# A graph layer: index lists in transfers of 16 chunks, twelve and seven source columns loaded row by row

**Profile.** One profiled execution on the slowest core, in us unless ns is written; L12 is line 12 of the kernel. 1 busy time (PEld: TensorE's weight loads), 2 busy tenths in 40 slices (PEclk: granted clock), 3 DMA queues, 4 the chain that ended last, 5 costly groups with the idle time before them and its releaser, 6 DMA issues.

```text
span 910.0 us, 27255 instructions
## 1 busy us (share of the span) xinstructions
PE 848.2 (93%) x7462; PEld 759.3 (83%) x7462; DVE 600.6 (66%) x2556; ACT 229.5 (25%) x505; POOL 678.4 (75%) x709
## 2 busy tenths in 40 slices
PE   1499999999999999999999999999999999998754
PEld 1388988899888888988988889888998889997753
DVE  6956676766776676767667667676677667675322
ACT  1312222122222222212312122221222222222221
POOL 7777777777777777777777777777777777777772
PEclk9799999999999999999999999999999999999775
DMA  9333333333333343333433333333333343333221
GB/s 215 88 77 93 81 95 90 89 99 82 96 95 81 95 98 82 96 83 94 98 83 96 98 82 95 80 97 99 80 97 86 93 98 81 95 96 81 53 43 21
DMA packets 84916, 81.54 MB, mean 90 GB/s; under 512 B 60918, under 2 KB 60918, under 8 KB 84760
## 3 DMA queue, kind: packets, MB, share of 16 engines
q0 software_dynamic: 22432, 34.46, 18.1%
q1 hardware_dynamic: 47028, 39.73, 15.6%
q10 hardware_dynamic: 15300, 5.56, 2.6%
HBM read 77.28 MB, written 2.40 MB: 88 GB/s over the span
## 4 chain that ended last, share of the span: by engine, by line
PE 77%; POOL 10%; issue 5%; DVE 5%; ACTq 1%; DMA 1%; ACT 0%; DVEq 0%; POOLq 0%
PE side_ps L865 38%; PE ep L843 16%; PE win_ps L875 12%; POOL x_src L387 10%; PE tp L830 8%; PE node_ps L884 1%; PE node_ps L891 1%; ACTq L469 1%; PE win_ps L851 1%; DVE left L561 1%; DVE left L557 1%; DMA x_rows<-in_x 1%; DVE pieces L559 0%; DVE hots L613 0%; DVE pieces L563 0%
## 5 line engine op out<-in xcount | busy, mean ns | idle before, releaser
L387 POOL DMA_INDIRECT x_src<-in_x,src_idx x701 | 677.7, 967 | 214.7 <-issue 210.1
L865 PE MATMUL side_ps<-pieces,hots 128*128 128x288 bf16 (+1 forms) x3234 | 428.0, 287 | 0.3 <-DVE hots L613 0.3
L865 PEld LDWEIGHTS side_ps<-pieces,hots 128*128 128x128 bf16 (+1 forms) x3234 | 316.9, 98 | 74.5 <-DVE hots L613 0.5
L613 DVE TENSOR_SCALAR hots<-side_off 128x256 bf16<-128x256 int16 (+1 forms) x1617 | 257.9, 247 | 26.8 <-PE side_ps L865 24.6
L428 ACT ACTIVATE attr_t<-tp 96x512 f32<-96x512 f32 x196 | 105.5, 587 | 487.1 <-PE tp L830 287.6
L843 PE MATMUL ep<-w_edge_t,attr_t 97*128 97x96 f32 x1564 | 194.3, 278 | 18.6 <-DVE msg L646 17.8
L843 PEld LDWEIGHTS ep<-w_edge_t,attr_t 97*128 97x128 f32 x1564 | 187.1, 195 | 25.6 <-issue 19.3
L875 PE MATMUL win_ps<-onehot,msg 128*96 128x96 f32 x1564 | 155.4, 255 | 2.7 <-ACT msg L437 2.7
L875 PEld LDWEIGHTS win_ps<-onehot,msg 128*96 128x96 f32 x1564 | 150.7, 171 | 5.2 <-ACT msg L437 2.9
L682 DVE TENSOR_TENSOR sums_t<-sums_t,win_ps 96x96 f32 x98 | 24.6, 251 | 192.4 <-PE win_ps L875 188.7
L646 DVE TENSOR_TENSOR msg<-ep,x_src 128x384 f32<-128x384 f32 x196 | 99.1, 539 | 23.9 <-DMA x_src<-in_x,src_idx 19.9
(11 more groups left out here) (61 smaller groups left out, 202.5 us busy)
## 6 DMA issues: line engine op xcount, KB each, us to landing
attr<-in_edge_attr SPq DMA_DIRECT2D x97, 384.0 KB
x_row<-in_x SPq DMA_DIRECT2D x1280, 0.4 KB
x_src<-in_x,src_idx POOLq DMA_INDIRECT x701, 2.4
x_act<-in_x ACTq DMA_DIRECT2D x640, 0.4 KB
x_rows<-in_x ACTq DMA_DIRECT2D x4, 576.0 KB, 9.8
out<-y ACTq DMA_DIRECT2D x48, 48.0 KB
src_idx<-in_src SPq DMA_DIRECT2D x97, 4.0 KB
dst_idx<-in_dst SPq DMA_DIRECT2D x97, 4.0 KB
```

The costliest lines, as they stand in the source:

```text
L387: nc.gpsimd.indirect_dma_start(out=x_src[0:pc, s, k, :], out_offset=None, in_=x, in_offset=bass.IndirectOffsetOnAxis(ap=src_idx[s][0:pc, k ...
L613: nc.vector.tensor_scalar(hots[0:at, b, :, :], side_off[i % 2][0:at, :, :], float(P * b), None, ALU.is_equal).then_inc(hot_made, 1)
L865: last = nc.tensor.matmul(side_ps[:, c, 0:PIECES * F], hots[0:at, b, c, :], pieces[0:at, b, :, :], start=(b == 0), stop=(b == XT))
```

**Starting point.**

| | before |
|---|---|
| median of 3 runs | 915.3 us (913.68 to 918.29) |
| profiled execution | 911.93 us |
| its span | 910.0 us |
| PE busy | 848.2 us (93%) |
| POOL busy | 678.4 us (75%) |
| DVE busy | 600.6 us (66%) |
| ACT busy | 229.5 us (25%) |

**Reference program.**

```python
# x: (6250, 96) f32; src, dst: (100000,) i32, sorted by dst; edge_attr: (100000, 96) f32
def layer(x, src, dst, edge_attr, W_edge, b_edge, eps, W1, b1, W2, b2):
    ea = edge_attr @ W_edge.T + b_edge
    msg = relu(x[src] + ea)
    aggr = segment_sum(msg, dst, num_segments=6250)
    h = (1.0 + eps) * x + aggr
    h = relu(h @ W1.T + b1)
    return h @ W2.T + b2

out = layernorm(x + layer(x, src, dst, ...), axis=-1)
```

**Change tried.** The indices of all chunks get a place of their own in SBUF and come in nine transfers for each list: chunk 0; chunks 1 to 5; five transfers of 16 chunks; chunks 86 to 96; and the last chunk. SyncE loads 12 columns row by row in place of 10 (64 rows first, then 16 for a chunk), ScalarE 7 in place of 5 (32 rows before its loop, then 10 for a chunk). VectorE makes the one-hot blocks that are used behind a chunk's projection one step earlier, and offsets the side indices ahead of the normalization. In the last chunk ScalarE applies ReLU ahead of the root and the store of the node tile. ScalarE's test of the flag is turned around, with the two branches exchanged.

```diff
--- before.py
+++ after.py
@@ -16,15 +16,17 @@
 HALF = 4
 W = 96
 SLOTS = 6
+INDEX_CUTS = (0, 1, 6, 22, 38, 54, 70, 86)
 TAKEN = 2
 PAIRS = 33
 PIECES = 3
-ROW_TILES = 10
-ROWS_FIRST = 48
-ROWS_EACH = 14
+ROW_TILES = 12
+ROWS_FIRST = 64
+ROWS_EACH = 16
 ROWS_READ = 16
-ACT_TILES = 5
-ACT_ROWS = 8
+ACT_TILES = 7
+ACT_FIRST = 32
+ACT_EACH = 10
 BATCH = 7
 LN_EPS = 1e-5
 
@@ -88,12 +90,12 @@
 
     act_rowed = []
     for q in range(ACT_TILES):
-        c = P * (q + 1) // ACT_ROWS + 2
+        c = (P * (q + 1) - ACT_FIRST) // ACT_EACH + 2
         while c in pair_of or c in row_tile_of:
             c += 1
         act_rowed.append(c)
     act_tile_of = {t: q for q, t in enumerate(act_rowed)}
-    assert len(act_tile_of) == ACT_TILES and max(act_rowed) < LAST and P % ACT_ROWS == 0
+    assert len(act_tile_of) == ACT_TILES and max(act_rowed) < LAST
 
     def shape_of(t):
 
@@ -105,6 +107,10 @@
             return KL
         return K - TAKEN if t in pair_of else (K - 1 if t in row_tile_of or t in act_tile_of else K)
 
+    def batch_of(t):
+
+        return len(INDEX_CUTS) if t == LAST else sum(1 for low in INDEX_CUTS if low <= t) - 1
+
     def uses(t):
 
         return t // SLOTS + 1
@@ -148,8 +154,8 @@
         def sem(name):
             return ctx.enter_context(nc.semaphore(name))
 
-        src_idx = [sb(f"src_idx{s}", [P, K], I32) for s in range(SLOTS)]
-        dst_idx = [sb(f"dst_idx{s}", [P, K], I32) for s in range(SLOTS)]
+        src_idx = sb("src_idx", [P, CHUNKS, K], I32)
+        dst_idx = sb("dst_idx", [P, CHUNKS, K], I32)
         attr = [sb(f"attr{s}", [P, K, F]) for s in range(SLOTS)]
         x_src = sb("x_src", [P, SLOTS, K, F])
         row_src = [sb(f"row_src{m}", [1, P], I32) for m in range(2)]
@@ -218,8 +224,8 @@
         mlp = node_ps[:, P:P + F]
         col_f = node_ps[:, 2 * P:2 * P + W]
 
-        src_loaded = [sem(f"src_loaded{s}") for s in range(SLOTS)]
-        dst_loaded = [sem(f"dst_loaded{s}") for s in range(SLOTS)]
+        src_loaded = [sem(f"src_loaded{b}") for b in range(len(INDEX_CUTS) + 1)]
+        dst_loaded = [sem(f"dst_loaded{b}") for b in range(len(INDEX_CUTS) + 1)]
         attr_loaded = [sem(f"attr_loaded{s}") for s in range(SLOTS)]
         gathered = [sem(f"gathered{s}") for s in range(SLOTS)]
         last_gathered = sem("last_gathered")
@@ -291,19 +297,20 @@
 
         @block.sync
         def _(sp):
-            def load_src(t):
+            def load_indices(of, to, loaded, b):
+
+                if b < len(INDEX_CUTS):
+                    low, high = (INDEX_CUTS + (FULL,))[b:b + 2]
+                    sp.dma_start(to[:, low:high, :],
+                                 of[low * CHUNK:high * CHUNK].rearrange("(c p k) -> p c k", p=P, k=K)
+                                 ).then_inc(loaded[b], 16)
+                else:
+                    sp.dma_start(to[0:PL, LAST, 0:KL], of[FULL * CHUNK:E].rearrange("(p k) -> p k", k=KL)
+                                 ).then_inc(loaded[b], 16)
+
+            def load_attr(t):
 
                 s, (pc, kc) = t % SLOTS, shape_of(t)
-                sp.dma_start(src_idx[s][0:pc, 0:kc],
-                             src[bass.ds(t * CHUNK, pc * kc)].rearrange("(p k) -> p k", k=kc)
-                             ).then_inc(src_loaded[s], 16)
-
-            def load_rest(t):
-
-                s, (pc, kc) = t % SLOTS, shape_of(t)
-                sp.dma_start(dst_idx[s][0:pc, 0:kc],
-                             dst[bass.ds(t * CHUNK, pc * kc)].rearrange("(p k) -> p k", k=kc)
-                             ).then_inc(dst_loaded[s], 16)
                 sp.dma_start(attr[s][0:pc, 0:kc, :],
                              edge_attr[bass.ds(t * CHUNK, pc * kc), :].rearrange("(p k) f -> p k f", k=kc)
                              ).then_inc(attr_loaded[s], 16)
@@ -336,18 +343,21 @@
                     if p == P - 1 and q + 2 < ROW_TILES:
                         load_row_src(q + 2)
 
-            load_src(0)
+            load_indices(src, src_idx, src_loaded, 0)
             sp.wait_ge(src_loaded[0], 16)
-            load_rest(0)
-            for t in range(1, SLOTS):
-                load_src(t)
-            load_rest(1)
+            load_attr(0)
+            load_indices(dst, dst_idx, dst_loaded, 0)
+            load_indices(src, src_idx, src_loaded, 1)
+            load_indices(dst, dst_idx, dst_loaded, 1)
+            load_attr(1)
             for q in range(2):
                 load_row_src(q)
             for j in range(PARTS):
                 sp.wait_ge(x_loaded[j], 16)
             for t in range(2, SLOTS):
-                load_rest(t)
+                load_attr(t)
+            load_indices(src, src_idx, src_loaded, 2)
+            load_indices(dst, dst_idx, dst_loaded, 2)
             for q in range(ACT_TILES):
                 first = act_rowed[q] * CHUNK + K - 1
                 with nc.allow_non_contiguous_dma(reason="a column of a chunk's sources as one row"):
@@ -357,13 +367,11 @@
             load_rows(0, ROWS_FIRST)
             for t in range(SLOTS, CHUNKS):
                 u = t - SLOTS
-                sp.wait_ge(gathered[t % SLOTS], gathered_by(u))
-                if u in pair_of:
-                    sp.wait_ge(side_taken, pair_of[u] + 1)
-                load_src(t)
                 sp.wait_ge(turned, 2 * u + 2)
-                sp.wait_ge(dst_taken, u + 1)
-                load_rest(t)
+                load_attr(t)
+                if t in INDEX_CUTS:
+                    load_indices(src, src_idx, src_loaded, INDEX_CUTS.index(t) + 1)
+                    load_indices(dst, dst_idx, dst_loaded, INDEX_CUTS.index(t) + 1)
                 load_rows(ROWS_FIRST + u * ROWS_EACH, ROWS_FIRST + u * ROWS_EACH + ROWS_EACH)
             sp.wait_ge(y_ready, TILES)
             sp.dma_start(out[XT * P + SPREAD:N, :], y[XT % 2][SPREAD:XREST, :]).then_inc(end_stored, 16)
@@ -381,12 +389,13 @@
                 s, pc = t % SLOTS, shape_of(t)[0]
                 if t >= SLOTS:
                     pool.wait_ge(added, 2 * (t - SLOTS) + 2)
-                pool.wait_ge(src_loaded[s], 16 * uses(t))
+                if t == 0 or batch_of(t) != batch_of(t - 1):
+                    pool.wait_ge(src_loaded[batch_of(t)], 16)
                 for k in range(pooled(t)):
                     landed = last_gathered if t == LAST and k < HALF else gathered[s]
                     nc.gpsimd.indirect_dma_start(
                         out=x_src[0:pc, s, k, :], out_offset=None, in_=x,
-                        in_offset=bass.IndirectOffsetOnAxis(ap=src_idx[s][0:pc, k:k + 1], axis=0),
+                        in_offset=bass.IndirectOffsetOnAxis(ap=src_idx[0:pc, t, k:k + 1], axis=0),
                     ).then_inc(landed, 16)
 
         @block.scalar
@@ -412,6 +421,24 @@
             act.dma_start(w2_t[F:F + 1, :], b2.rearrange("(a f) -> a f", a=1)).then_inc(bias_loaded[1], 16)
             act.dma_start(b1_col[:], b1.rearrange("(f a) -> f a", a=1)).then_inc(bias_loaded[2], 16)
 
+            rows = []
+
+            def load_rows(low, high):
+
+                for e in range(low, min(high, ACT_TILES * P)):
+                    q, p = e // P, e % P
+                    if p == 0:
+                        act.wait_ge(act_src_loaded[q], 16)
+                        if q >= 2:
+                            act.wait_ge(added, 2 * act_rowed[q - 2] + 2)
+                    if p % ROWS_READ == 0:
+                        _, rows[:] = nc.values_load_multi_w_load_instructions(
+                            act_src[0:1, q, p:p + ROWS_READ], engines=[mybir.EngineType.Activation],
+                            min_val=0, max_val=N - 1,
+                            skip_runtime_bounds_check_because="every source is a row of x")
+                    act.dma_start(x_act[q % 2][p:p + 1, :], x[bass.ds(rows[p % ROWS_READ], 1), :]
+                                  ).then_inc(act_loaded[q % 2], 16)
+
             act.wait_ge(eps_ready, 1)
             for g in range(XGROUPS + 1):
                 act.wait_ge(x_turned, g + 1)
@@ -455,20 +482,6 @@
                 act.wait_ge(y_ready, j + 1)
                 act.dma_start(out[j * P:j * P + n, :], y[m][0:n, :]).then_inc(stored[m], 16)
 
-            def load_rows(t):
-                q, p = t * ACT_ROWS // P, t * ACT_ROWS % P
-                if q < ACT_TILES:
-                    if p == 0:
-                        act.wait_ge(act_src_loaded[q], 16)
-                        if q >= 2:
-                            act.wait_ge(added, 2 * act_rowed[q - 2] + 2)
-                    _, rows = nc.values_load_multi_w_load_instructions(
-                        act_src[0:1, q, p:p + ACT_ROWS], engines=[mybir.EngineType.Activation],
-                        min_val=0, max_val=N - 1, skip_runtime_bounds_check_because="every source is a row of x")
-                    for r in range(ACT_ROWS):
-                        act.dma_start(x_act[q % 2][p + r:p + r + 1, :], x[bass.ds(rows[r], 1), :]
```

(43 more changed lines are left out.)

**Forecast.** The prediction saw TensorE and GpSimd near their limits, with only GpSimd's gathers and the last chunk's tail setting the end. Savings of 5.0, 2 and about 2.5 us, 9.5 in sum, took 915.3 to 906 us, range 901 to 912.

**Effect.** Run time went up by 9.1%.

The changed kernel takes 998.9 us (median of four runs, 997.18 to 1001.31), the kernel before 914.8 us in the same comparison: a ratio of 1.0914, interval 1.0876 to 1.0953. The forecast was 906 us.

What follows compares the result with a forecast made beforehand.

Steps and rivals of the forecast that it cites:

- ScalarE is busy 25%, and two more row transfers a chunk fit into its idle time: On ScalarE, in each chunk: two more row transfers cost little, as the engine is busy only 25%; no loss was counted.
- the one-hot compares of VectorE keep their number and come earlier: On VectorE: making the same one-hot compares earlier costs little; no loss was counted.
- The slack that the forecast counted on for a delay at the start: TensorE's slack at the end absorbs a first chunk delayed by a few microseconds.
- The rival that was named: SyncE's queue: two index transfers of 2,048 pieces each delay attributes and rows, five times; about 925 us, chance of slower 0.09.
- Four gathers fewer: On GpSimd: two more columns each fetched by SyncE and ScalarE save four gathers of 1.25 us, 5.0 us.
- the end of the waits for indices: On GpSimd: index loads far ahead remove its 3.1 us of waiting for source indices, of which 2 us were counted.
- the gather that ended at 885.2: On GpSimd, at the end: taken as the last gather, followed by its landing and the last chunk's tail, about 24 us.
- the earlier ReLU: In the tail: the last chunk's ReLU no longer waits behind the previous node tile's root and store, about 2.5 us gained.
- The 32 rows ahead of ScalarE's loop: At the start, on ScalarE: these transfers may delay the first chunk by a few microseconds.

**Why the prediction was wrong.**

The forecast was 906 us, 1% faster; measured were 998.9 us, 9.1% slower.

**Main cause.** ScalarE runs its statements in order: store of the normalized node tile, row transfers, copy of the next attributes, and TensorE's projection needs that copy. The change makes this chain longer in two places. VectorE normalizes the tile behind 16 blocks of one-hot compares, where eight of them stood ahead of it before, and ScalarE then issues ten row transfers, at times with a read of 16 indices, where it issued eight with a read of eight. In one step out of the middle the tile came some 1.2 us later against TensorE's projection, and the copy 6.40 us after the start of the store instead of 4.62. TensorE waited 65.4 us for the copy, against 0.3 us before, and with the waits up to 3.0 us long its clock fell again and again, so that the same 7462 matmuls were busy 894.2 us instead of 848.2. With nothing changed but the row transfers put ahead of the store on ScalarE, the kernel took 894.1 us (ratio to the kernel before 0.9753): waits 3.3 us, busy 841.0 us. Between the profiles of these two kernels, 999.4 and 891.0 us long, lie 62.1 us of that wait and 53.2 us of busy time. Their sum is 7 us more than the 108.4 us difference; other idle time fills that, as at the end of the faster one, where TensorE waits for gathers. Of the 53.2 us the clock makes some 43: an estimate, from TensorE's busy time behind 100 us in windows of 1 us, each times what its granted clock lacked of full speed (48.7 us against 5.6). The rest is open.

**The step that failed: "ScalarE is busy 25%, and two more row transfers a chunk fit into its idle time".** Issuing a transfer does not count as busy. Each holds ScalarE for some 0.39 us, the read of 16 indices for 1.3 us in the median (a read of eight: 0.72 us), and in the trace of before the copy came at 411.54 us for a projection at 412.18, right behind ScalarE's own row transfers. This could be read before the run: 199.5 us of ScalarE's idle time ahead of the copy are put down to "issue" there, time in which it waited for no other engine. With ScalarE's rows alone changed in the kernel before, it took 920.1 us (ratio 1.0077), and TensorE waited 25.2 us for the copy. On the same point the Trainium skill, "DMA: Bandwidth & Descriptors", section "Issuing engines are not separate DMA queues", says that the sequencer's time to start a DMA is usually small next to the DMA. How long one transfer of 384 bytes itself takes, no row here shows. Ten of them in a row ahead of the copy, with one read of 16 indices, held ScalarE for 5.76 us, and TensorE waited for what stood behind them.

**The second: "the one-hot compares of VectorE keep their number and come earlier".** True, and not harmless: what comes earlier pushes the normalization back, and ScalarE's store waits for it. With VectorE's order alone changed in the kernel before, it took 933.8 us (1.0233), with 36.8 us of waits for the copy. With the normalization alone moved ahead of the blocks in the changed kernel, it took 899.1 us (0.9861), with 3.6 us of waits.

**What was left out as well: the loss is more than the sum of its parts.** ScalarE's rows alone cost 0.8%, VectorE's order alone 2.3%, both 9.1%, though each came alone into a kernel without the change's other gains. The waits nearly add (25.2 + 36.8 against 65.4 us). Two things do not. First, TensorE had a reserve at the end, where it waited for gathers: 30.0 us idle behind 800 us before, 15.3 and 14.4 us with one edit. The slack that the forecast counted on for a delay at the start was real; a delay in every second step uses it up and goes on. Second, TensorE's clock fell five times between 100 and 840 us with either edit and 17 times with both, against none before. Its busy time is 848.4 and 849.9 us with one edit and 894.2 us with both; the 848.2 us of the kernel before include work at 0.80 and less of full clock behind 850 us, so they are no measure of a clock that never falls. At one wait in the changed kernel, 2.73 us of idle time at full clock were followed by a granted clock of 0.61 and then 0.50, that is 1.2 GHz, until about 416 us, while TensorE worked without a pause. The Trainium skill, "TensorE: Matmul & The Clock Gate", section "What's actually happening", calls the throttled state the default one that activity releases; the trace agrees in that the clock was back at 0.97 from 416 to 420 us, after that work.

**The rival that was named was the wrong one.** It was that index transfers of 16 chunks would hold up attributes and rows. They stand unchanged in the three kernels that took 894 to 899 us, and GpSimd waited 1.3 us for source indices in all, at its first gather.

**The expected gains, once the chain was in order.** Four gathers fewer were put at 5 us and the end of the waits for indices at 2. In the kernel with the normalization moved up, busy time and idle time of the gathers were 667.2 + 213.6 us, where they were 677.7 + 214.7 before: 11.6 us less. Of these 5.0 are the four gathers, as forecast. The waits for indices fell from 3.1 to 1.3 us, but the idle time per gather stayed the same, so this term gave nothing that can be seen. The other 6.6 us come from a gather that took 957 ns in the mean instead of 967, which no term had: luck, as far as the forecast goes. I also took the gather that ended at 885.2 for the last one, because the chain of waits runs through it; it belongs to the chunk before the last, and seven more follow, six of them those of the last chunk, the last from 892.90 us. In the kernel with the normalization moved up that last one began at 881.31, and from there to the last normalization it is 8.25 us instead of 11.25. So the tail gained 3 us where the earlier ReLU was put at 2.5; the ReLU was not tried alone. From the last normalization to the end of the span it is 3.1 to 3.3 us in the changed kernel and the three made from it by one edit, and 5.8 to 6.0 us in the kernel before and the two made from that: some 2.6 us that the forecast did not have. What in the change gives them was not tried. The 32 rows ahead of ScalarE's loop did what was forecast: the first projection began at 51.1 us instead of 48.2.

**What to carry to other kernels.**

An engine's busy share does not tell whether it can take more transfers: look for its statements that another engine needs soon, and at how early they were done before. On an engine that works in order, put what waits for a late result (a store) behind what needs nothing (row transfers), and count at each reordering who waits for the piece that moves back. When several small delays fall on one handover to TensorE, expect more than the sum of what each costs alone: a reserve at the end is there once, and the clock may go as well. And compare the clock window by window: equal busy totals can hide a clock that fell in other places.

**What the runs showed of the hardware that was not expected.**

- TensorE's clock fell behind short waits, and not behind each. In the two kernels made from the one before by ScalarE's rows alone and by VectorE's order alone it fell behind ten of the 37 waits for the copy of 1.0 to 1.7 us, for instance at 283 us behind 1.15 us, and not behind the 1.53 us at 173.5 us. In the changed kernel it fell behind 16 of the 18 waits of 2.2 to 3.0 us. These are the waits between 100 and 900 us, with the clock read in windows of 1 us.
- GpSimd's gathers took 949 to 957 ns in the mean in all five kernels with VectorE's new order of work, also the one that has nothing else of the change (953 ns), and 967 and 969 ns in the two with the old one. Why was not tried.
- Transfers of 2,048 pieces of 32 bytes, twice in a row in SyncE's queue, held up no gather: in all four kernels that have them GpSimd waited once for a source index, 1.3 us at its first gather, whose indices come in a transfer of their own.
